# A four-stage transformer kernel: the step orders of its four engines written out anew

## The chip, the cores and the metric

The kernel runs on the 8 cores of one Trainium2 chip. Every core runs the same program on its own half of one of four sequences, and no core waits for another. The metric is the device time of one execution in microseconds (us), that of the slowest core.

## The reference

x has 4 sequences of 1024 tokens with 128 channels, in fp32. Four sublayers follow each other, each as `x = x + layernorm(f(layernorm(x)))`:

```python
# 1 linear attention, 16 heads of 8: q, k = elu(.)+1
kv = jnp.cumsum(k[..., :, None] * v[..., None, :], axis=2)
o = jnp.einsum('bhnd,bhnde->bhne', q, kv)          # then @ Wo.T + bo
# 2 mixture of experts: 16 experts of 64, best 2 by softmax, and one shared
z = jnp.einsum('te,teh,ehd->td', cw, h, W2); ys = gated(xf @ Ws1) @ Ws2
# 3 state-space layer: rms norm, skip and input product, causal convolution of 4 taps, silu,
#   delta = softplus(...), B and C of 16 states each, then for every token
h = A_bar * h + (d_l * x_l)[:, :, None] * B_l[:, None, :]
y_l = jnp.einsum('ben,bn->be', h, C_l)             # then + x*W_D, * silu(skip), @ out_w.T, + resid
# 4 mixture of experts: 8 experts of 341, best 2
out = jnp.einsum('ne,enc->nc', route, sum over h of silu(h1) * h2 @ w3)
```

The matmuls of the experts are made in three passes of split operands (`split_product`), so that they keep fp32's precision.

## The kernel before

Each core has 1024 tokens as 8 tiles of 128. Its own half are tiles 4 to 7; tiles 0 to 3 are the tokens before them (zeros on the even cores), which the running sums need. Attention and the first MoE work on both groups of four tiles, the later stages give results for the second group alone.

The stages, in the order of time:

- Attention, tile by tile. ScalarE normalizes (`normalize`), TensorE transposes (`zT`), projects (`qkv`), VectorE makes the features (`feature`), GpSimd the products of key and value (`kv`), TensorE their running sums (`sums`), VectorE multiplies with the query (`query`) and reduces (`output_row`), TensorE transposes and adds the state of the tiles before (`oT`) and projects (`y`). `end(0,g,0)` takes the statistics of the result, `end(0,g,1)` adds it to x and takes those of x.
- MoE 0: for group g and block k of 128 hidden units, TensorE makes gate and up (`block`, six passes), ScalarE the silu, VectorE the product (`product`) and its routing weight (`weigh`), for which TensorE spreads a row of weights over the partitions (`row`), and TensorE the down product (`down`). `route` is the choice of experts, small steps on VectorE. The weights' low parts are made ahead by `split` on ScalarE (L758) and then on GpSimd (L664).
- The state-space layer. `sprep(g, part)` prepares group g: normalize (0), transpose and carry over (1, GpSimd's part is L623), copy (2, L844), input product and convolution (3 and 4; for g = 1 TensorE's L1608), silu (4), the product for delta, B and C (5, L1616), copies of it (6, 7), the product for delta (7, L1623), softplus (8 to 11). `skip` is the skip product (L1631) and its silu.
- The entry states: the first group is not scanned, its 16 end states are sums. For state n ScalarE makes the power (`power`, L927), GpSimd multiplies it with delta x (`weigh_power`, L633), TensorE spreads row B n (`B`, L1636), and VectorE multiplies and sums (`gather`, L1311). For n = 0, 3, 6, 9 VectorE's `weigh_row` (L1322) takes GpSimd's place.
- The scan of the second group. For state n ScalarE makes the decay (L939) and copies B (L948) and in part C (L958), GpSimd the input (`input`, L645), VectorE scans two halves (`scan`, L1337) and multiplies by C (`output`, L1346; for five states GpSimd, L656), TensorE adds up (`add`, L1646). Then `gate` (L1354), `out`, `residual` and the stage's end.
- MoE 1, on tiles 4 to 7, with 22 blocks.

Nothing plans at run time or build time. Each compute engine's steps stand in a list, `ORDER['act']` (ScalarE), `ORDER['dve']` (VectorE), `ORDER['pe']` (TensorE) and `ORDER['pool']` (GpSimd), and the engine's function for a step issues its waits and its instructions. An engine takes its list strictly in order: a step whose wait is open holds all behind it. SyncE's list of transfers is a fixed piece of code (L497 to L518). Waits are on semaphores that count how often a step was done, so each step waits for the same events wherever it stands. Buffers are rings of two to four, and a step that fills one waits for the last reader of what was there. Those that the argument uses are short:

```python
# ScalarE, sprep part 2
act.wait_ge(MAM["ln_transposed"], g + 1)
act.wait_ge(MAM["carry_ready"], g + 1)
# GpSimd, weigh_power
pool.wait_ge(MAM["power_ready"], 2 * n + 2)
if due(n - 2):
    pool.wait_ge(MAM["half_gathered"], 2 * (n - 2))
# TensorE, B of group 0, kk = n
pe.wait_ge(MAM["half_gathered"], 2 * (kk - 1))
# VectorE, weigh_row
dve.wait_ge(MAM["b_spread"], n + 1)
# TensorE, sprep part 7, second half
pe.wait_ge(MAM["bc_part_ready"], g + 1)   # from VectorE's sprep part 6
```

## Time and profile before

| | us |
|---|---|
| median of 2 runs | 291.08 (290.73 to 291.43) |
| the profiled execution, its own time | 288.49 |
| its span, slowest core (core 5) | 286.4 |
| spans of the eight cores | 283.8 to 286.4 |
| busy: TensorE, VectorE, ScalarE, GpSimd | 239.0, 212.8, 156.1, 145.7 |

The trace is that of one execution, on its slowest core. Each row of a timeline gives the start in us, how long it took, engine, line, operation, tiles and shapes, the number of instructions merged into it, and in brackets how long the engine had been idle before it and what ended that. PE is TensorE, DVE VectorE, ACT ScalarE, POOL GpSimd. A wait on an engine costs time only where that engine, or what it releases, sets the end of the stage.

### The profile page before, as it was taken

How to read it: one execution, taken by the hardware profiler on the slowest of the kernel's cores; microseconds unless marked ns; L12 is line 12 of the kernel's file. 1: busy time of each engine (PE TensorE's matmuls, PEld its weight loads, DVE VectorE, ACT ScalarE, POOL GpSimd, SP SyncE). 2: the span in 40 equal slices, each digit the busy share in tenths (PEclk: the TensorE clock that was granted, in tenths of full speed). 3: DMA queues.
4: the chain of work that ended last, by engine and by line, in shares of the span. 5: the costliest groups of instructions: out<-in, count | busy, mean ns of one | idle time of the engine just before them, and what ended most of it. 6: DMA issues, size and time to landing. Idle time of an engine off the chain costs nothing.

```text
span 286.4 us, 3223 instructions; the slowest of 8 cores (283.8 to 286.4 us)
## 1 busy us (share of the span) xinstructions
PE 239.0 (83%) x821; PEld 131.3 (46%) x821; DVE 212.8 (74%) x472; ACT 156.1 (54%) x332; POOL 145.7 (51%) x135
## 2 busy tenths in 40 slices
PE   1989879999999999696752499787889899999990
PEld 0446545756575534342211145333344666566740
DVE  5257878996896779867897999999936566555544
ACT  2266565648355482799994677577503732333411
POOL 4176956034112003594997999989684110422202
PEclk9999999999999999997655579799999999999996
DMA  3880000000000007000000000000000002222101
GB/s 74 227 247 3 5 0 1 2 0 1 0 0 3 0 0 248 2 0 0 0 1 0 1 0 0 0 0 0 2 0 0 2 2 82 82 82 82 30 0 37
DMA packets 6471, 8.73 MB, mean 30 GB/s; under 512 B 2163, under 2 KB 5043, under 8 KB 6454
## 3 DMA queue, kind: packets, MB, share of 16 engines
q1 hardware_dynamic: 6454, 8.53, 10.4%
q8 instruction: 7, 0.11, 0.2%
q14 instruction: 10, 0.08, 0.1%
HBM read 8.27 MB, written 0.26 MB: 30 GB/s over the span
## 4 chain that ended last, share of the span: by engine, by line
PE 48%; DVE 20%; ACT 11%; POOL 8%; issue 8%; DMA 3%; SPq 1%; POOLq 0%; DVEq 0%; ACTq 0%
PE PS L1536 11%; DVE mh L1337 6%; PE PS L1458 6%; PE PS L1462 6%; PE PS L1459 6%; PE PS L1397 5%; PE PS L1646 4%; ACT mpow L927 3%; DMA X<-in_x 3%; DVE mP L1346 2%; PE PS L1520 2%; POOL mdB L633 2%; DVE X L1042 2%; POOL mdB L645 2%; DVE bnx L1002 2%
## 5 line engine op out<-in xcount | busy, mean ns | idle before, releaser
L1636 PE MATMUL PS<-mparts,pickr 128*128 128x512 f32 x48 | 27.3, 638 | 22.3 <-DVE mdB L1311 13.3
L800 ACT ACTIVATE silu<-PS 128x512 f32<-128x512 f32 x40 | 23.4, 594 | 31.7 <-PE PS L1462 30.9
L664 POOL TENSOR_TENSOR wsplit<-raw,wsplit 128x256 fp32r<-128x256 f32 x31 | 21.9, 730 | 35.5 <-ACT wsplit L758 35.5
L1337 DVE TENSOR_TENSOR_SCAN mh<-PS,entry,mdB 128x512 f32<-128x512 f32 x32 | 38.3, 1261 | 1.3 <-POOL mdB L645 1.3
L645 POOL TENSOR_TENSOR mdB<-mdx,ys 128x1024 f32<-128x1024 f32 x16 | 37.5, 2360 | 2.6 <-DVE mdx L1290 1.4
L1536 PE MATMUL PS<-hidden,raw 128*128 128x512 f32 x80 | 38.2, 596 | 0.0
L1458 PE MATMUL PS<-z,wsplit 128*128 128x512 f32 x80 | 37.1, 464 | 0.1
L1214 DVE TENSOR_TENSOR hidden<-PS,silu 128x512 f32<-128x512 f32 x40 | 27.1, 685 | 12.7 <-PE PS L1462 7.4
L1223 DVE TENSOR_TENSOR hidden<-PS,hidden 128x512 f32<-128x512 f32 x38 | 25.5, 686 | 14.2 <-PE PS L1520 14.2
L1646 PE MATMUL PS<-mP,ident 128*128 128x512 f32 x64 | 30.6, 618 | 2.4 <-DVE mP L1346 2.4
L633 POOL TENSOR_TENSOR mdB<-mpow,mdx 128x1024 f32<-128x1024 f32 x12 | 28.0, 2360 | 7.5 <-ACT mpow L927 7.5
L1459 PE MATMUL PS<-z,wsplit 128*128 128x512 f32 x80 | 31.6, 395 | 0.0
L1462 PE MATMUL PS<-z,wsplit 128*128 128x512 f32 x80 | 31.6, 395 | 0.0
L939 ACT ACTIVATE PS<-mdl,aneg 128x512 f32<-128x512 f32 x32 | 21.9, 691 | 14.9 <-DVE mh L1337 14.7
L1386 PE MATMUL PS<-onesb 128*128 128x512 bf16 x93 | 23.9, 415 | 5.8 <-DMA carry<-in_carry 5.8
L1636 PEld LDWEIGHTS PS<-mparts,pickr 128*128 128x128 f32 x48 | 10.8, 233 | 38.8 <-DVE mdB L1311 17.1
L535 POOL TENSOR_TENSOR vx<-mvy,eps 128x4 f32<-128x4 f32 (+1 forms) x8 | 1.6, 197 | 49.0 <-DVE mvy L1028 49.0
L1311 DVE SCALAR_TENSOR_TENSOR mdB<-PS,mdB 128x512 f32<-128x512 f32 x32 | 20.5, 687 | 7.5 <-POOL mdB L633 6.8
L1536 PEld LDWEIGHTS PS<-hidden,raw 128*128 128x128 f32 x80 | 14.9, 191 | 12.2 <-issue 7.8
L1646 PEld LDWEIGHTS PS<-mP,ident 128*128 128x128 f32 x64 | 12.8, 202 | 16.4 <-issue 11.8
L601 POOL TENSOR_TENSOR akv<-aphi,av 128x1024 f32<-128x1024 f32 x8 | 15.6, 1950 | 9.2 <-DVE aphi L1086 9.2
L1458 PEld LDWEIGHTS PS<-z,wsplit 128*128 128x128 f32 x80 | 15.1, 189 | 7.2 <-issue 2.7
(187 smaller groups left out, 452.2 us busy)
## 6 DMA issues: line engine op xcount, KB each, us to landing
raw<-in_wm SPq DMA_DIRECT2D x10, 576.0 KB, 5.7
wtaps<-in_taps_wide SPq DMA_DIRECT2D x1, 512.0 KB, 4.3
X<-in_x SPq DMA_DIRECT2D x1, 256.0 KB, 7.5
out_x<-X SPq DMA_DIRECT2D x2, 128.0 KB, 1.9
X<-in_x SPq DMA_DIRECT2D x1, 192.0 KB, 3.3
wqkv<-in_wqkv SPq DMA_DIRECT2D x1, 192.0 KB, 3.8
raw<-in_wm SPq DMA_DIRECT2D x1, 192.0 KB, 2.3
wskip<-in_wskip SPq DMA_DIRECT2D x1, 128.0 KB, 4.4
```

Of the source, the lines that this page charges most:

```text
L633: pool.tensor_tensor(mdB[:, n % 3], mpow[:, j % DECAYS], mdx[:, 0], ALU.mult)\
L645: pool.tensor_tensor(mdB[:, kk % 3], mdx[:, 1], mBs[n % 2].rearrange("p (o t) -> p o t", o=1).to_broadcast([P, 2, GW]), ALU.mult).then_inc ...
L1214: dve.tensor_tensor(buf["hidden"][:, kk % HIDDEN, :], bank(M_UP[kk % 2]), buf["silu"][:, kk % 2, :], ALU.mult)\
L1223: dve.tensor_tensor(h, bank(M_ROW), h, ALU.mult).then_inc(f["weighted_ready"], 1)
L1337: dve.tensor_tensor_scan(mh[:, n % 3, h, :], bank(S_DEC[h]), mdB[:, kk % 3, h, :], entry[:, h, n:n + 1], ALU.mult, ALU.add).then_inc(MAM[" ...
L1386: mm(bank(k), onesb[:, :], onesb[:, :].rearrange("p (o t) -> p o t", o=1).to_broadcast([P, 4, P]), start=True, stop=True)
L1458: mm(dst, w[0], x[:, 0], start=start, stop=False)
L1459: mm(dst, w[1], x[:, 0], start=False, stop=False)
L1462: return mm(dst, w[0], x[:, 1], start=False, stop=stop)
L1536: mm(bank(M_SUM), raw[:, s, b, 2, :], buf["hidden"][:, kk % HIDDEN, :], start=(k == 0), stop=(k == B - 1))\
L1636: return mm(bank(k), pickr[:, j:j + 1].to_broadcast([P, P]), mparts[:, g, :], start=True, stop=True)
L1646: r = mm(bank(S_SUM[h]), ident[:, :], mP[:, weighed_slot(n), h, :], start=False, stop=(n == ADDED[-1]))
```

## The change

The four lists are written out anew. No step is added or taken away, and no function, buffer, semaphore or transfer is changed. Most of the steps keep their neighbours; the lists of ScalarE, TensorE and GpSimd are changed in every stage, that of VectorE up to gather 11 and in MoE 1. The diff, cut to the places that the prediction speaks of:

```diff
 ORDER = {
     'act': [
...
-        ('split', 0, 1), ('features', 2), ('qT', 1), ('zT', 4), ('split', 0, 2), ('split', 0, 3), ('split', 0, 4),
...
-        ('const', 0), ('qT', 4), ('result', 0), ('normalize', 7), ('zT', 7), ('features', 6), ('split', 0, 8),
-        ('oT', 4), ('qT', 5), ('qT', 6), ('features', 7), ('moe_norm', 0, 0), ('prep', 0, 0, 0), ('prep', 0, 0, 1),
-        ('oT', 5), ('qT', 7), ('const', 1), ('oT', 6), ('silu', 0, 0, 0), ('silu', 0, 0, 1), ('silu', 0, 0, 2),
...
-        ('sprep', 1, 0), ('sprep', 1, 2), ('power', 0), ('power', 1), ('power', 2), ('power', 3), ('split', 1, 0),
-        ('split', 1, 1), ('split', 1, 2), ('power', 4), ('power', 5), ('sprep', 1, 4), ('skip',), ('power', 6),
-        ('power', 7), ('power', 8), ('sprep', 1, 7), ('sprep', 1, 6), ('power', 9), ('power', 10), ('power', 11),
-        ('power', 12), ('power', 13), ('sprep', 1, 8), ('power', 14), ('sprep', 1, 9), ('power', 15), ('split', 1, 3),
-        ('B', 0), ('decay', 0), ('B', 1), ('B', 2), ('decay', 1), ('B', 3), ('decay', 2), ('B', 4), ('B', 5),
-        ('decay', 3), ('split', 1, 4), ('C', 2), ('B', 6), ('decay', 4), ('decay', 5), ('split', 1, 5),
...
-        ('B', 14), ('decay', 13), ('B', 15), ('C', 11), ('decay', 14), ('residual',), ('decay', 15), ('C', 14),
...
+        ('qT', 1), ('split', 0, 2), ('normalize', 4), ('const', 0), ('features', 3), ('normalize', 5),
...
+        ('features', 6), ('result', 0), ('oT', 4), ('split', 0, 4), ('qT', 5), ('split', 0, 5), ('qT', 6),
+        ('const', 1), ('features', 7), ('split', 0, 6), ('split', 0, 7), ('moe_norm', 0, 0), ('split', 0, 8),
+        ('prep', 0, 0, 0), ('oT', 5), ('qT', 7), ('prep', 0, 0, 1), ('silu', 0, 0, 0), ('oT', 6), ('silu', 0, 0, 1),
...
+        ('moe_result', 0, 1), ('sprep', 1, 0), ('sprep', 1, 2), ('power', 0), ('power', 1), ('power', 2),
+        ('split', 1, 0), ('split', 1, 1), ('power', 3), ('power', 4), ('power', 5), ('skip',), ('sprep', 1, 4),
+        ('power', 6), ('power', 7), ('sprep', 1, 7), ('sprep', 1, 6), ('power', 8), ('power', 9), ('power', 10),
+        ('power', 11), ('power', 12), ('power', 13), ('sprep', 1, 8), ('power', 14), ('sprep', 1, 9), ('power', 15),
+        ('B', 0), ('decay', 0), ('B', 1), ('B', 2), ('decay', 1), ('B', 3), ('C', 2), ('decay', 2), ('B', 4), ('B', 5),
+        ('decay', 3), ('residual',), ('decay', 4), ('B', 6), ('B', 7), ('split', 1, 2), ('split', 1, 3),
...
     'dve': [
-        ('shift', 2), ('feature', 0), ('mask', 0), ('feature', 1), ('query', 0), ('output_row', 0), ('feature', 2),
...
-        ('output_row', 2), ('query', 3), ('output_row', 3), ('feature', 5), ('query', 4), ('end', 0, 0, 0),
-        ('mask', 3), ('output_row', 4), ('end', 0, 0, 1), ('feature', 6), ('mask', 4), ('query', 5), ('feature', 7),
...
+        ('feature', 0), ('shift', 2), ('mask', 0), ('feature', 1), ('query', 0), ('feature', 2), ('output_row', 0),
...
+        ('mask', 2), ('query', 3), ('mask', 3), ('output_row', 3), ('feature', 5), ('query', 4), ('end', 0, 0, 0),
+        ('output_row', 4), ('feature', 6), ('end', 0, 0, 1), ('mask', 4), ('query', 5), ('mask', 5), ('feature', 7),
...
-        ('sprep', 0, 3), ('weigh', 0, 1, 5), ('product', 0, 1, 7), ('weigh', 0, 1, 6), ('sprep', 0, 6),
-        ('weigh', 0, 1, 7), ('product', 0, 1, 8), ('sprep', 0, 8), ('sprep', 0, 9), ('end', 1, 1, 0), ('sprep', 0, 10),
-        ('end', 1, 1, 1), ('sprep', 0, 11), ('suffix',), ('weigh_row', 0), ('gather', 0), ('gather', 1), ('gather', 2),
-        ('weigh_row', 3), ('gather', 3), ('gather', 4), ('gather', 5), ('weigh_row', 6), ('gather', 6), ('gather', 7),
-        ('sprep', 1, 6), ('gather', 8), ('weigh_row', 9), ('gather', 9), ('gather', 10), ('gather', 11),
...
+        ('sprep', 0, 3), ('weigh', 0, 1, 5), ('product', 0, 1, 7), ('product', 0, 1, 8), ('sprep', 0, 6),
+        ('weigh', 0, 1, 6), ('weigh', 0, 1, 7), ('sprep', 0, 8), ('sprep', 0, 9), ('end', 1, 1, 0), ('sprep', 0, 10),
+        ('end', 1, 1, 1), ('sprep', 0, 11), ('suffix',), ('weigh_row', 0), ('gather', 0), ('gather', 1),
+        ('weigh_row', 3), ('gather', 2), ('gather', 3), ('gather', 4), ('gather', 5), ('weigh_row', 6), ('gather', 6),
+        ('sprep', 1, 6), ('gather', 7), ('weigh_row', 9), ('gather', 8), ('gather', 9), ('gather', 10), ('gather', 11),
...
     'pe': [
...
-        ('oT', 2), ('state', 3), ('sums', 4), ('oT', 3), ('y', 2), ('zT', 6), ('y', 3), ('qT', 4), ('qT', 5),
-        ('qkv', 6), ('oT', 4), ('zT', 7), ('state', 4), ('sums', 5), ('qT', 6), ('y', 4), ('qkv', 7), ('state', 5),
-        ('sums', 6), ('prep', 0, 0, 0), ('qT', 7), ('state', 6), ('oT', 5), ('prep', 0, 0, 1), ('sums', 7), ('oT', 6),
...
+        ('y', 1), ('zT', 6), ('oT', 2), ('sums', 4), ('oT', 3), ('qT', 4), ('zT', 7), ('y', 2), ('y', 3), ('qkv', 6),
+        ('state', 4), ('oT', 4), ('qT', 5), ('qT', 6), ('sums', 5), ('y', 4), ('qkv', 7), ('state', 5), ('sums', 6),
+        ('qT', 7), ('oT', 5), ('prep', 0, 0, 0), ('state', 6), ('prep', 0, 0, 1), ('sums', 7), ('block', 0, 0, 0),
...
-        ('sprep', 1, 1), ('sprep', 1, 3), ('B', 0, 2), ('sprep', 1, 4), ('B', 0, 3), ('skip',), ('B', 0, 4),
-        ('B', 0, 5), ('B', 0, 6), ('sprep', 1, 5), ('B', 0, 7), ('B', 0, 8), ('B', 0, 9), ('sprep', 1, 7),
...
+        ('result', 0, 1), ('warm', 2, 7, 2), ('warm', 3, 7, 2), ('warm', 32, 7, 2), ('sprep', 1, 1), ('skip',),
+        ('sprep', 1, 3), ('B', 0, 2), ('B', 0, 3), ('sprep', 1, 4), ('B', 0, 4), ('B', 0, 5), ('sprep', 1, 5),
+        ('B', 0, 6), ('B', 0, 7), ('sprep', 1, 7), ('B', 0, 8), ('B', 0, 9), ('B', 0, 10), ('B', 0, 11), ('B', 0, 12),
...
     'pool': [
...
-        ('split', 0, 2), ('split', 0, 3), ('split', 0, 4), ('split', 0, 5), ('kv', 5), ('deviation', 0, 0, 0),
-        ('deviation', 0, 0, 1), ('kv', 6), ('kv', 7), ('split', 0, 6), ('split', 0, 7), ('prep', 0, 0, 0),
-        ('deviation', 0, 1, 0), ('split', 0, 8), ('deviation', 0, 1, 1), ('prep', 0, 1, 0), ('taps',),
-        ('deviation', 1, 0, 0), ('scales', 0), ('sprep', 0, 1), ('sprep', 1, 1), ('deviation', 1, 1, 0), ('scales', 1),
-        ('residual',), ('weigh_power', 1), ('weigh_power', 2), ('weigh_power', 4), ('weigh_power', 5),
...
-        ('split', 1, 0), ('output', 5), ('input', 9), ('input', 10), ('input', 11), ('output', 8), ('input', 12),
-        ('input', 13), ('input', 14), ('output', 11), ('input', 15), ('split', 1, 1), ('output', 14), ('split', 1, 2),
...
+        ('kv', 4), ('split', 0, 3), ('kv', 5), ('deviation', 0, 0, 0), ('split', 0, 4), ('kv', 6),
+        ('deviation', 0, 0, 1), ('kv', 7), ('split', 0, 5), ('split', 0, 6), ('split', 0, 7), ('prep', 0, 0, 0),
+        ('deviation', 0, 1, 0), ('deviation', 0, 1, 1), ('sprep', 0, 1), ('split', 0, 8), ('taps',), ('prep', 0, 1, 0),
+        ('deviation', 1, 0, 0), ('scales', 0), ('deviation', 1, 1, 0), ('scales', 1), ('residual',), ('sprep', 1, 1),
+        ('weigh_power', 1), ('weigh_power', 2), ('weigh_power', 4), ('weigh_power', 5), ('split', 1, 0),
...
+        ('input', 14), ('output', 11), ('input', 15), ('split', 1, 1), ('split', 1, 2), ('split', 1, 3),
+        ('split', 1, 4), ('output', 14), ('split', 1, 5), ('split', 1, 6), ('split', 1, 7), ('split', 1, 8),
```

## Rows read from the trace of the kernel before

**Rows 1.** Windows of time, core 5: length, then each engine's busy us (instructions), clock, DMA.

```profile
17.20:58.40 41.20, 37.16 (x168) 23.33 (x168) 33.82 (x81) 25.13 (x87) 24.11 (x24) 1.00 0.10 24
58.40:107.40 49.00, 48.87 (x179) 28.62 (x180) 38.90 (x108) 28.39 (x53) 9.65 (x16) 1.00 0.00 1
...
118.30:157.50 39.20, 25.70 (x46) 10.94 (x47) 30.41 (x78) 35.13 (x59) 30.34 (x13) 0.69 0.00 1
157.50:211.90 54.40, 42.99 (x97) 19.47 (x96) 50.41 (x43) 32.97 (x58) 50.48 (x26) 0.87 0.00 0
...
224.70:278.30 53.60, 53.50 (x193) 33.51 (x193) 32.17 (x65) 19.25 (x39) 10.22 (x15) 1.00 0.16 48
```

**Rows 2.** Timeline of TensorE in attention, rows that begin after a wait.

```profile
35.85 0.32 PE L1376 MATMUL PS<-biasb,onesb 128*128 128x384 bf16 x1 [1.22 <-ACT aqT L713]
...
43.10 1.98 PE L1397 MATMUL PS<-akv,tri 128*128 128x512 f32 x4 [0.97 <-POOL akv L601]
...
46.99 1.04 PE L1488 MATMUL PS<-wg,zf 128*128 128x16 f32 x8 [0.49 <-ACT z L769]
...
58.44 0.39 PE L1520 MATMUL PS<-cwT,wide 96*128 96x512 bf16 x1 [0.69 <-ACT cwT L792]
```

**Rows 3.** Timeline of VectorE at the start of attention.

```profile
13.47 0.87 DVE L1002 BATCH_NORM_STATS2 bnx<-X 128x6 f32<-128x128 f32 x4 [5.55 <-DMA X<-in_x]
...
14.67 0.39 DVE L1086 SCALAR_TENSOR_TENSOR aphi<-PS,aex 128x256 f32<-128x256 f32 x1
```

**Rows 4.** Timeline of ScalarE there: the exponential of tile 0.

```profile
13.39 0.42 ACT L738 ACTIVATE aex<-amn 128x256 f32<-128x256 f32 x1
```

**Rows 5.** Timeline of VectorE in the middle of attention.

```profile
34.45 0.89 DVE L1024 BATCH_NORM_STATS2 bny<-PS 128x6 f32<-128x128 f32 x4
...
35.79 0.17 DVE L1033 TENSOR_SCALAR mvn<-mvy 128x4 f32<-128x4 f32 x1
...
40.21 1.22 DVE L1095 TENSOR_TENSOR aprod<-PS,aphi 128x1024 f32<-128x1024 f32 x1
```

**Rows 6.** Timeline of GpSimd there: key-value product 6.

```profile
41.10 1.95 POOL L601 TENSOR_TENSOR akv<-aphi,av 128x1024 f32<-128x1024 f32 x1
```

**Rows 7.** Timeline of TensorE at the end of MoE 0: the last transposes.

```profile
106.73 0.66 PE L1453 MATMUL PS<-ident,yT 128*128 128x128 f32 x4
```

**Rows 8.** Timeline of VectorE there: statistics of MoE 0's result.

```profile
107.70 0.88 DVE L1024 BATCH_NORM_STATS2 bny<-PS 128x6 f32<-128x128 f32 x4
```

**Rows 9.** Timeline of GpSimd from 84 to 150 us.

```profile
93.43 0.19 POOL L623 TENSOR_TENSOR mxn<-mxn,carry 128x3 f32<-128x3 f32 x1 [5.92 <-PE PS L1600]
...
117.94 0.23 POOL L571 TENSOR_TENSOR mr<-mt,RS 128x4 f32<-128x4 f32 x1
...
134.26 13.95 POOL L633 TENSOR_TENSOR mdB<-mpow,mdx 128x1024 f32<-128x1024 f32 x6 [3.92 <-ACT mpow L927]
148.88 2.37 POOL L633 TENSOR_TENSOR mdB<-mpow,mdx 128x1024 f32<-128x1024 f32 x1 [0.68 <-ACT mpow L927]
```

**Rows 10.** Timeline of ScalarE from 116 to 130 us.

```profile
117.75 0.69 ACT L844 ACTIVATE mxn<-PS,nw 128x512 f32<-128x512 f32 x1 [0.75 <-PE PS L1453]
...
123.24 1.01 ACT L758 ACTIVATE wsplit<-raw 128x256 fp32r<-128x256 f32 x3
...
128.01 1.27 ACT L863 ACTIVATE mxs<-PS,cb 128x512 f32<-128x512 f32 x2
```

**Rows 11.** Timeline of TensorE from 117 to 160 us.

```profile
122.26 3.61 PE L1608 MATMUL PS<-mxn,wtaps 128*128 128x512 f32 x8
...
138.02 0.79 PE L1636 MATMUL PS<-mparts,pickr 128*128 128x512 f32 x1 [2.84 <-DVE mdB L1311]
138.74 3.78 PE L1623 MATMUL PS<-md,wd 64*128 64x512 f32 x4
```

**Rows 12.** Timeline of VectorE there: weigh_row 9.

```profile
140.20 1.22 DVE L1322 TENSOR_TENSOR mdB<-PS,mdx 128x1024 f32<-128x1024 f32 x1
```

**Rows 13.** Windows for TensorE alone: length, busy (instructions), granted clock, DMA share, GB/s.

```profile
138.00:140.00 2.00, 1.98 (x3) 0.50 0.00 0
```

164 lines of the change are left out of this document (83 added, 81 removed), and 12 rows, old and new, of the table ORDER.

## The prediction

> **What bounds the kernel now.** I read the stage windows first, then the timelines of the single engines around the places that the diff touches, because a new order can gain only where the engine that sets a stage's end waits. The stage windows [rows 1] give five verdicts. In both MoE stages TensorE is busy 48.87 of 49.00 us and 53.50 of 53.60: no order of the same matmuls shortens these 102.6 us. In the scan VectorE is busy 50.41 us of 54.40, without the 3.8 us at its end in which it waits for the last sums: it has next to no idle time, and its own list of scans and outputs is untouched. In attention TensorE has 41.20 - 37.16 = 4.04 us of idle time, and in the stage of powers and gathers ScalarE is busy 35.13 of 39.20. So the order can pay in attention, and it can pay or cost between 107 and 157 us.
>
> **Attention.** Its idle time is a few waits [rows 2]: 1.22 us for a copied query, 0.97 for a key-value product, 0.49 for the copied input of the gate, and 0.69 for the copied weights before the first routing row; some short ones make up the rest. Three edits bear on them.
> VectorE's feature 0 now precedes the statistics of the last four tiles, which wait 5.55 us for a transfer of x and then push feature 0 to 14.67 [rows 3]. Its last input, ScalarE's exponential, is there by 13.8 [rows 4], so everything behind it can start up to 0.8 us sooner. Followed step by step with the durations of the rows (1.95 us for a key-value product, 1.98 for its running sums, 1.22 for a query product and as much for the reduction behind it [rows 2, 5, 6]), the lead stays 0.7 to 0.8 us up to tile 3.
> In the middle it shrinks. Output row 4 now stands behind the first part of end(0,0), 1.5 us from its first statistics to the negated mean [rows 5], and TensorE has oT 4 ahead of sums 5. It would reach oT 4 near 35.0 and wait until VectorE is through at 37.0. That is 1.9 us in place of the 1.22 above.
> Then it grows. Feature 6 now precedes end(0,0,1), so product 6 on GpSimd starts at 38.9 instead of 41.10 [rows 6], behind one more split. Sums 6 starts at 41.3 for 43.10 [rows 2], held by query 5. The gate's matmuls start at 46.0 for 46.99, as ScalarE's copy waits for the transposes behind oT 5. Constants 1 move from 49 us to a wait of ScalarE near 38.7; their loads have long landed. From the gate to the routing weights VectorE has the same list of work, so the first routing row comes at 57.5 for 58.44 [rows 2]. I take **-0.9 us**; bounds are 0 (all of it lost at oT 4) and -4.0 (every wait of the stage gone).
>
> **The MoE stages.** TensorE has the same matmuls and stays full, so what is moved in them is worth nothing. The cover is its own list: where a weighing comes late it has a block of six passes to issue. If that fails, one routing handshake shows, about 0.7 us of weighing. At the end of the first one, VectorE's product 8 is moved ahead of weighing 6. The end step can then start with TensorE's last transpose, 106.73 + 0.66 = 107.39 [rows 7], instead of 107.70 [rows 8]: **-0.2 us**. The second MoE stage is entered at the same time, since its logits of the second half wait for ScalarE's copy anyway. Its loads on SyncE keep their counts of waits, and downs 2 and 5 that release them shift by under one block.
>
> **A small step on GpSimd.** sprep(1,1), 0.19 us of work that puts the carry before the second group's input, ran at 93.43 [rows 9], in a hole of 5.92 us. It moves behind `residual`, whose last instruction starts at 117.94 and takes 0.23. ScalarE's copy of the transposed input (L844) waits for it and started at 117.75 [rows 10]. It would now start at 118.5: **+0.75 us**, with the two ScalarE powers, both convolutions and the skip product queued behind it. GpSimd has nothing to wait for in that stretch, so I see no other end than this.
>
> **Powers and gathers.** ScalarE runs without a hole from the copy to power 14, which it ends at 148.8, when GpSimd's product 14 starts [rows 9]. One split fewer stands in that chain (three took 1.01 us [rows 10]): **-0.34**. The one that stood after power 15 was covered by a wait, worth nothing. GpSimd's split(1,0) moves into its hole of 3.92 us [rows 9], also nothing. In the scan its four splits before output 14 take 2.8 us where one of 0.7 and 2.29 us of waiting stood, so they just fit.
> TensorE: the skip product, four passes, goes ahead of the convolutions, and rows B 2 and B 3 stand between them. B 3 has to wait for gather 1, near 125.5. The second convolution (eight passes, 3.61 us [rows 11]) then ends at 129.3 to 130.0, not 125.9. ScalarE needs it for its second silu, which was at 128.6 [rows 10] and comes at 130.05, with 0.41 us of delay and the skip's silus of 1.09 us now ahead of it. It is just in time: 0.
> VectorE is where it turns. sprep(1,6) now stands before gather 7, and weigh_row 9 before gather 8. weigh_row 9 needs row B 9. In TensorE's new list B 8 and B 9 stand behind sprep(1,7), whose second half waits for that very sprep(1,6). Rows of before: B 9 alone at 138.02, the four passes of L1623 from 138.74 in 3.78 us [rows 11], weigh_row 9 at 140.20 [rows 12]. Worked out: B 6 lands at 134.5 behind the product of L1616, weigh_row 6 and gather 6 end at 137.1, sprep(1,6) at 137.8, gather 7 at 139.0. TensorE's second half then takes two passes of 0.85 us at the low clock, B 8 and B 9 0.43 each: B 9 lands at 140.4 to 140.9. weigh_row 9 (1.2 us), then gather 8 ends at 142.9 to 143.3. Product 11 on GpSimd waits for gather 8, where it before ran in a row of six of 2.33 us each [rows 9]; products 11, 12 and 13 end at 149.8 to 150.4, and product 14 starts then and not at the 148.88 + 0.75 - 0.34 = 149.3 of ScalarE's chain: **+0.8 us** (0.5 to 1.1). The lower bound is 0, product 11 never held; the upper one is gather 8 a further pass or two late, 1.9.
> The clock decides part of this. From 138 to 140 the granted clock is 0.50, 1.2 GHz [rows 13], after 2.84 us in which TensorE waited [rows 11]. At 2.4 GHz a pass takes 0.43 us as in L1608, sprep(1,7) and the rows end 1 us sooner, and the term is 0.
> The Trainium skill says in "TensorE: Matmul & The Clock Gate", Part 1, that the low clock is the idle state and activity releases the full one. By that rule the busier list could win the full clock here, for 290.4 in all; the trace agrees so far as the fall after the wait goes.
>
> **Scan.** VectorE is the bound and its list stays, so only a late operand can count. `residual` (four copies on ScalarE) moves from between decays 14 and 15 to between decays 3 and 4, where copies and a split leave. C 2 goes ahead of decay 2. Both fit to within 0.1 us. Sums that TensorE adds start earlier. I take 0, with up to +1.
>
> **Sum.** -0.9 - 0.2 + 0.75 - 0.34 + 0.8 = +0.1 us against the profiled execution's own 288.49 (span 286.4). The median of the two runs shown, 291.08, is 2.6 us above that, and a forecast of a median goes by it: **291.2 us**, no change.
>
> **Rivals.** (1) Faster: attention gives 2.5 us, and row B 9 comes at the full clock so that weigh_row 9 holds nothing. For it: 4.04 us of idle time are there, and my walk strings together some sixty steps, so that a query product or a sum a few tenths off would move its waits. Against: output row 4 depends on VectorE, whose list is plainly longer there. 291.1 - 2.5 - 0.2 + 0.4 = 288.8. (2) Slower, one mechanism: the second convolution runs at the low clock. TensorE's hole before L1608 grows by 0.75 us, and the convolution starts 3.5 us later; at 0.86 a pass it takes 6.9 us from 125.75 and ends at 132.6. ScalarE's second silu waits 2.6 us and with it every power behind; it decides from an end later than 130.1. On top of the carry and gather terms, with a later row 9: 291.1 - 0.9 - 0.2 + 0.4 + 2.6 + 0.9 = 293.9. Against: the window from 118.3 on has eight busy passes at full clock first. (3) Nothing at all moves because every moved step was covered: 291.1, which I count with the forecast.
>
> **Numbers.** Forecast with (3) 0.55, rival 1 0.22, rival 2 0.17, anything else 0.06. The range 288.3 to 293.7 takes in rival 1 and nearly all of rival 2. Two per cent, which is about what a measurement of this kernel tells from no change, is 5.8 us: below 285.3 would need more than all of attention's idle time, above 296.9 two mishaps of rival 2's size. Faster 0.03, same 0.93, slower 0.04.
>
> **What would show it.** L844 released by GpSimd at about 0.75 us behind the transposes; a wait of VectorE for TensorE before weigh_row 9, and GpSimd's six products broken into two and four; oT 4 waiting for L1112 for over 1 us; the first routing row about 1 us earlier; MoE stages of 49.0 and 53.6 us. I would be wrong if attention's TensorE idle time fell under 2 us, if the second MoE stage or the scan changed its length by over 1 us, or if L844 were not held.

## The result: half a per cent faster

The changed kernel takes 288.72 us (median of 43 executions, 287.41 to 292.88); the kernel before, timed beside it in 42 executions, 290.62. The ratio is 0.9947, 95% interval 0.993 to 0.9965: 1.5 us, more than the measurement's own uncertainty and less than two per cent. The forecast was no change, 291.2. In some executions one or both dies (groups of four cores) are granted a TensorE clock under 0.9 on average and the time is some 3 per cent longer; the ratios leave these out, the core spans below are of undisturbed dies alone, and e10, e12, e14 and e16 have too few undisturbed executions for a ratio.

The page of the changed kernel's profiled execution, 288.53 us, says little by itself. The busy times are within 2 us of those of before:

```profile
span 286.5 us, 3223 instructions; the slowest of 8 cores (283.5 to 286.5 us)
PE 237.0 (83%) x821; PEld 130.5 (46%) x821; DVE 213.3 (74%) x472; ACT 156.5 (55%) x332; POOL 145.4 (51%) x135
PE 56%; DVE 16%; POOL 9%; ACT 9%; issue 7%; DMA 1%; SPq 0%; POOLq 0%; DVEq 0%; ACTq 0%
```

Even the span is the same as before, 286.5 for 286.4. A single profiled execution does not show the gain. What does show something is the length of each stage, taken on all eight cores of a trace between the same instruction of both kernels (medians over the cores; in brackets lowest and highest where they differ):

| stage, from and to | before | after | difference |
|---|---|---|---|
| start to the first prefix sums (L1397) | 15.4 [14.7, 17.2] | 15.2 [14.1, 16.3] | see below |
| to the first routing row (L1520) | 41.20 | 40.77 | -0.43 |
| to zs of the second layer norm, second half (L829) | 56.91 | 56.40 | -0.51 |
| to GpSimd's weigh_power 14 (L633) | 33.53 | 34.7 [34.6, 35.4] | +1.0 to +1.9 |
| to `gate` (L1354) | 63.03 [63.0, 63.8] | 63.1 [63.0, 64.1] | 0 to +1.0 |
| to the last router logits (L1488) | 12.64 | 12.79 | +0.15 |
| to the last down product (L1536) | 53.18 | 52.99 | -0.19 |
| to the end | 8.67 | 8.67 | 0 |

From the first prefix sums to the end the changed kernel is not faster at all: it takes 269.3 us or more on every core, and 270.8 to 271.1 on three, against 269.2 on most cores of before. So in these two traces the gain lies ahead of the first prefix sums. What the later stages win, the stage of powers gives back.

Here is the start in the changed kernel. Timeline of VectorE, core 5: start, duration, engine, line, operation, tiles, shapes, count, and in brackets the idle time before it and what ended it.

```profile
7.51 0.32 DVE L1006 BATCH_NORM_AGGREGATE MV<-bnx 128x2 f32<-128x6 f32 x3
12.80 0.42 DVE L1086 SCALAR_TENSOR_TENSOR aphi<-PS,aex 128x256 f32<-128x256 f32 x1 [4.97 <-ACT aex L738]
13.14 0.86 DVE L1002 BATCH_NORM_STATS2 bnx<-X 128x6 f32<-128x128 f32 x4
```

Feature 0 (L1086) now goes the moment ScalarE's exponential is there. In [rows 3] the same engine waited 5.55 us for the last x tiles, and feature 0 stood behind them. Part of the earlier start is not the order's: the exponential itself ended at 13.81 us there and at 12.77 here.

The middle of attention and the exit of MoE 0, TensorE, core 5; the waits of [rows 2] and [rows 7] have become these:

```profile
35.73 0.49 PE L1420 MATMUL PS<-ident,ao 128*128 128x128 f32 x2 [1.48 <-DVE ao L1112]
39.83 1.96 PE L1397 MATMUL PS<-akv,tri 128*128 128x512 f32 x4 [0.31 <-DVE aprod L1095]
44.66 1.03 PE L1488 MATMUL PS<-wg,zf 128*128 128x16 f32 x8 [1.04 <-ACT z L769]
56.16 0.39 PE L1520 MATMUL PS<-cwT,wide 96*128 96x512 bf16 x1 [0.69 <-ACT cwT L792]
...
104.21 0.66 PE L1453 MATMUL PS<-ident,yT 128*128 128x128 f32 x4 [0.22 <-ACT yT L807]
```

Between the first sums and the first routing row, and between that row and the last transposes of MoE 0, TensorE has as many matmuls as before. Windows of the change, then MoE 0 of before (the first window of before is in [rows 1]), in the columns of [rows 1]:

```profile
15.39:56.15 40.76, 36.59 (x168) 23.95 (x168) 33.82 (x81) 26.08 (x88) 24.04 (x24) 1.00 0.12 37
56.16:104.20 48.04, 47.82 (x174) 27.91 (x174) 38.79 (x108) 27.14 (x51) 9.46 (x15) 1.00 0.00 1
```

```profile
58.44:106.72 48.28, 48.19 (x174) 28.03 (x174) 38.18 (x106) 27.67 (x52) 9.65 (x16) 1.00 0.00 1
```

Its idle time did not fall: 4.17 us for 4.04 in attention, 0.22 for 0.09 in MoE 0. What fell is the busy time of the same matmuls, by 0.57 and 0.37 us. In another order of neighbours they take a little less time; why is not found.

And the place that got longer. First ScalarE and GpSimd behind the second layer norm, then GpSimd's weighings, to be laid beside [rows 9] and [rows 10]:

```profile
115.61 0.69 ACT L844 ACTIVATE mxn<-PS,nw 128x512 f32<-128x512 f32 x1 [1.41 <-POOL mxn L623]
...
115.14 0.23 POOL L571 TENSOR_TENSOR mr<-mt,RS 128x4 f32<-128x4 f32 x1
115.33 0.19 POOL L623 TENSOR_TENSOR mxn<-mxn,carry 128x3 f32<-128x3 f32 x1
118.89 7.00 POOL L633 TENSOR_TENSOR mdB<-mpow,mdx 128x1024 f32<-128x1024 f32 x3 [3.37 <-ACT mpow L927]
127.83 2.37 POOL L633 TENSOR_TENSOR mdB<-mpow,mdx 128x1024 f32<-128x1024 f32 x1 [1.94 <-DVE mdB L1311]
...
133.29 6.99 POOL L633 TENSOR_TENSOR mdB<-mpow,mdx 128x1024 f32<-128x1024 f32 x3 [2.41 <-ACT mpow L927]
140.54 7.00 POOL L633 TENSOR_TENSOR mdB<-mpow,mdx 128x1024 f32<-128x1024 f32 x3 [0.26 <-DVE mdB L1311]
147.91 2.36 POOL L633 TENSOR_TENSOR mdB<-mpow,mdx 128x1024 f32<-128x1024 f32 x1 [0.37 <-ACT mpow L927]
```

ScalarE's copy waits 1.41 us for the carry where it waited 0.75 for the transposes, and GpSimd's rows of four and six weighings are broken into three, one, three and three. (On core 3, at full clock, the four stay together.) VectorE's weigh_row 9, which by the lists can wait only for row B 9, waits 0.94 us here and 1.8 to 2.2 on the five cores without the long low stretch told of below:

```profile
137.93 1.22 DVE L1322 TENSOR_TENSOR mdB<-PS,mdx 128x1024 f32<-128x1024 f32 x1 [0.94 <-issue]
```

### The profile page after: what moved, and what is told of

The parts are those of the page before. It is cut to its first block, busy times and chain, and to the rows that moved or that the text cites. A ratio compares the mean times of both kernels' runs of the same rounds, so it can differ in the third digit from the quotient of the medians.

```text
span 286.5 us, 3223 instructions; the slowest of 8 cores (283.5 to 286.5 us)
## 1 busy us (share of the span) xinstructions
PE 237.0 (83%) x821; PEld 130.5 (46%) x821; DVE 213.3 (74%) x472; ACT 156.5 (55%) x332; POOL 145.4 (51%) x135
## 4 chain that ended last, share of the span: by engine, by line
PE 56%; DVE 16%; POOL 9%; ACT 9%; issue 7%; DMA 1%; SPq 0%; POOLq 0%; DVEq 0%; ACTq 0%
PE PS L1536 12%; DVE mh L1337 7%; PE PS L1458 7%; PE PS L1459 6%; PE PS L1462 6%; PE PS L1646 4%; PE PS L1397 3%; PE PS L1608 3%; PE PS L1520 2%; PE PS L1386 2%; POOL mdB L633 2%; ACT mpow L927 2%; POOL RS L537 1%; POOL akv L601 1%; PE PS L1631 1%
## 5 line engine op out<-in xcount | busy, mean ns | idle before, releaser
L1536 PE MATMUL PS<-hidden,raw 128*128 128x512 f32 x80 | 38.0, 594 | 0.0
L1223 DVE TENSOR_TENSOR hidden<-PS,hidden 128x512 f32<-128x512 f32 x38 | 25.9, 688 | 14.1 <-PE PS L1520 13.9
L633 POOL TENSOR_TENSOR mdB<-mpow,mdx 128x1024 f32<-128x1024 f32 x12 | 28.1, 2361 | 8.4 <-ACT mpow L927 6.1
L1386 PE MATMUL PS<-onesb 128*128 128x512 bf16 x93 | 22.9, 403 | 5.7 <-DMA carry<-in_carry 5.7
L1536 PEld LDWEIGHTS PS<-hidden,raw 128*128 128x128 f32 x80 | 14.9, 190 | 12.0 <-issue 8.5
L601 POOL TENSOR_TENSOR akv<-aphi,av 128x1024 f32<-128x1024 f32 x8 | 15.6, 1952 | 8.3 <-DVE aphi L1086 8.3
L1646 PEld LDWEIGHTS PS<-mP,ident 128*128 128x128 f32 x64 | 12.5, 197 | 15.4 <-issue 12.0
L1458 PEld LDWEIGHTS PS<-z,wsplit 128*128 128x128 f32 x80 | 15.2, 190 | 6.5 <-issue 3.5
```

The costliest lines, as they stand in the source:

```text
L633: pool.tensor_tensor(mdB[:, n % 3], mpow[:, j % DECAYS], mdx[:, 0], ALU.mult)\
L1223: dve.tensor_tensor(h, bank(M_ROW), h, ALU.mult).then_inc(f["weighted_ready"], 1)
L1386: mm(bank(k), onesb[:, :], onesb[:, :].rearrange("p (o t) -> p o t", o=1).to_broadcast([P, 4, P]), start=True, stop=True)
L1458: mm(dst, w[0], x[:, 0], start=start, stop=False)
L1536: mm(bank(M_SUM), raw[:, s, b, 2, :], buf["hidden"][:, kk % HIDDEN, :], start=(k == 0), stop=(k == B - 1))\
L1646: r = mm(bank(S_SUM[h]), ident[:, :], mP[:, weighed_slot(n), h, :], start=False, stop=(n == ADDED[-1]))
```

## The experiments

Three theories. **A**: the gain is the start; the last x tiles land at a time that differs between cores and executions, feature 0 no longer waits for them, and the slowest of eight cores sets the time. **B**: the gain is the shorter middle of attention and MoE 0. **C**: no part has a gain of its own. All kernels differ from one of the two by lines of the order alone, but for four in which a load is moved. "Before" is timed beside each.

The time is that of the slowest of eight cores. So two things are given for a kernel: the ratio of its time to that of before, and the mean span of one core.

**Taking the orders apart.** Four kernels.

e1_start_only, on the kernel before:

```diff
     'dve': [
-        ('shift', 2), ('feature', 0), ('mask', 0), ...
+        ('feature', 0), ('shift', 2), ('mask', 0), ...
```

> The kernel before with one exchange: feature 0 stands ahead of shift 2 on VectorE, nothing else moves. Theory A (the gain of the change is the start: in the trace of before VectorE's first shift waits for the last x tiles, which land between 10.6 and 13.4 us depending on the core, and feature 0 stands behind it; the slowest core sets the time): 1.3 to 1.9 us faster, near 289.0, and the first prefix sums (L1397) at 15.4 instead of 17.2 us on a core whose last x tile lands late. Theory B (the gain comes from attention's middle and MoE 0, which got 0.9 us shorter between the first sums and the second layer norm's input): 0 to 0.3 us faster. Theory C (no part has a gain of its own; the 1.5 us are how the start of the launch and the clock fell): within 0.4 us of before.

e2_start_undone is the changed kernel with the same two steps the old way round.

> The changed kernel with that one exchange taken back: shift 2 first, feature 0 behind it. Theory A: the gain is gone, 290.3 to 291.0, level with before. Theory B: still 1.2 to 1.5 us faster than before. Theory C: within 0.4 us of the changed kernel, that is about 1.5 us faster than before or whatever the changed kernel does on this chip.

e3_first_half_new has the changed kernel's lists up to the end of MoE 0 (ScalarE up to `('power', 2)`, VectorE to `('sprep', 0, 11)`, TensorE to `('result', 0, 1)`, GpSimd to `('scales', 0)`) and the old ones behind; e4_second_half_new is the other way round.

> The new orders of all four engines up to the end of MoE 0, the old ones behind it. The stage between the second zs and weigh_power 14, which was 1.0 to 1.9 us longer in the changed kernel, has its old order. Theory A: start gain 1.5 to 1.9 and 0.9 from the middle, nothing given back: 2.4 to 2.8 us faster, near 288.0. Theory B: 1.5 to 2.4 us faster. Both say that the stage from zs to weigh_power 14 is 33.5 us again. Theory C: no different from the changed kernel.

> The old orders up to the end of MoE 0, the new ones behind it. Theories A and B alike: slower than before by what the changed kernel gives back in its second half, 0.8 to 1.5 us, near 291.7, with 34.6 to 35.4 us between the second zs and weigh_power 14. Theory C: within 0.4 us of before.

| kernel | ratio to before, 95% interval | in us | mean core span | spans of 287 us or more |
|---|---|---|---|---|
| before | 1 | 0 | 286.1 (556 cores) | 31% |
| all new (the change, and e17) | 0.9947 (0.993 to 0.9965) | -1.5 | 285.1 (404) | 6% |
| e1, start alone (and e10) | 0.9956 (0.9884 to 1.0028) | -1.3, unclear | 285.2 (56) | 5% |
| e2, all new but the start | 1.0008 (0.9979 to 1.0037) | +0.2 | 286.4 (92) | 32% |
| e3, first half new | 0.9907 (0.9871 to 0.9943) | -2.7 | 284.1 (88) | 1% |
| e4, second half new | 1.004 (0.9998 to 1.0081) | +1.2 | 287.4 (72) | 62% |

The ratios add up, each uncertain by 0.5 to 1.2 us (e1's by 2), and the mean spans, uncertain by 0.1 to 0.4, say the same more sharply. Without the start's exchange the gain is gone: the start is worth 1.7 us of the time and 1.3 us of a mean core. Alone, on the order of before, it brings a mean core 0.9 us. Of the rest, the second half costs 1.2 by either measure, and the first half's remainder brings 0.9 to 1.0, which is what the stages say (0.43 + 0.51). Theory C falls, theory B explains less than what the second half gives back. The trace of e1 shows the mechanism. Two cores whose last x tiles land at the same late time, 14.6 us; timelines of VectorE and TensorE, first with shift 2 ahead (e4, core 5), then with feature 0 ahead (e1, core 5):

```profile
14.64 0.87 DVE L1002 BATCH_NORM_STATS2 bnx<-X 128x6 f32<-128x128 f32 x4 [6.73 <-DMA X<-in_x]
...
15.85 0.39 DVE L1086 SCALAR_TENSOR_TENSOR aphi<-PS,aex 128x256 f32<-128x256 f32 x1
18.97 2.14 PE L1397 MATMUL PS<-akv,tri 128*128 128x512 f32 x4
```

```profile
13.23 0.42 DVE L1086 SCALAR_TENSOR_TENSOR aphi<-PS,aex 128x256 f32<-128x256 f32 x1 [5.05 <-ACT aex L738]
14.63 0.87 DVE L1002 BATCH_NORM_STATS2 bnx<-X 128x6 f32<-128x128 f32 x4 [0.98 <-DMA X<-in_x]
15.83 1.96 PE L1397 MATMUL PS<-akv,tri 128*128 128x512 f32 x4 [0.27 <-POOL akv L601]
```

The last row of each is TensorE's: the first prefix sums start at 18.97 us in the one and at 15.83 in the other.

**The start again, and on the fastest kernel.** e10_start_only_again is e1's kernel. e13_best_shift_first is the kernel e9, told of below, with shift 2 first.

> The same kernel as in the first experiment (the one before with feature 0 ahead of shift 2), timed anew, since only a few of its executions could be compared. Theory A (the start is the gain): 1.3 to 1.9 us faster, ratio 0.9935 to 0.9955, and no core whose first prefix sums come more than 11.2 us after the first normalization (L700), however late its last x tile lands. If the start is worth little, the ratio is 0.998 or more.

> The fastest kernel so far (new orders up to the end of MoE 0 and in MoE 1, old ones between) with shift 2 ahead of feature 0 again. Theory A: it loses 1.3 to 1.9 us, from 0.988 to 0.993 to 0.9945 of before; what is left is the 0.94 us of attention and MoE 0 and the 0.19 us of MoE 1. Theory B (the start is worth little and the middle is the gain): it stays at 0.988 to 0.990.

e10 gave no ratio. In its trace no core has its first prefix sums more than 10.8 us behind the first normalization, though one has its landing at 14.0 us. e13: ratio 0.9975 (0.9911 to 1.0039) where e9 has 0.9877, so it loses what A says or more, with a wide interval; the mean core span says it better, 285.2 us (88 cores) for the 283.9 of e9's order (124 cores, with e19), 1.4 us. Its slowest core landed its tiles at 13.7 and had its first sums at 17.55. Over all traces with the load in its usual place, the first prefix sums of the slowest of the eight cores came at 17.0, 17.2, 17.6 and 19.0 us with shift 2 first (four kernels), and at 15.1 to 16.7, mean 15.9, with feature 0 first (twelve kernels). Over single cores the median differs by 0.4 us (15.6 and 15.2) and the mean by 0.8; 8 of 32 cores come at 16.5 or later with shift 2 first, 1 of 96 with feature 0 first. It is a gain of the cores with a late landing, and the slowest of eight is mostly one of these.

**Making the landing later, or earlier.** In e14 and e15 the load of the last x tiles is issued behind 576 KB of weights, in e16 ahead of a group of constants.

```diff
             consts(2)
-            tokens(2)
             for c in range(PIECES[0]):
                 piece(0, c)
+                if c == 0:
+                    tokens(2)
```

```diff
+            tokens(2)
             consts(2)
-            tokens(2)
```

> The kernel before with the load of the last four x tiles issued behind the first 576 KB of expert weights instead of ahead of them, so that the tiles land later on every core (16 us and not 10.6 to 13.4). Theory A (shift 2 ahead of feature 0 hands the landing time on to everything behind): first prefix sums 3.8 us behind the landing on every core, 3 to 5 us slower than before. If the late landing is hidden, less than 1 us slower.

> The changed kernel with the same late load. Theory A: the first prefix sums stay at 10 to 11 us after the first normalization whatever the landing; VectorE waits in shift 2 only behind feature 0, so that later steps lose 1 to 2 us where the tiles land at 16 us: 1 to 3 us slower than the changed kernel, and 2 us or more ahead of the kernel before with the late load (against 1.5 us with the normal one). If the order at the start is worth nothing, both lose the same.

> The kernel before, its orders untouched, with the load of the last four x tiles issued ahead of the third group of constants (tri, heads, wo; 192 KB) instead of behind it, so that the tiles land 1 to 2 us earlier. Theory A: what the exchange of feature 0 and shift 2 brought, this brings too, since the landing no longer ends last: no core's first prefix sums behind 11.2 us after the first normalization, 1.0 to 1.8 us faster than before. If the start's gain was not the landing, it stays within 0.5 us of before.

> The changed kernel itself on this chip, beside the three others: 1.5 us faster than before (0.993 to 0.9965).

With the late load the tiles land at 14.2 to 15.9 us (e14) and 13.7 to 15.7 (e15). Timeline of VectorE, e14 core 0, then e15 core 2 (all lines are one higher in these two kernels):

```profile
15.95 0.88 DVE L1003 BATCH_NORM_STATS2 bnx<-X 128x6 f32<-128x128 f32 x4 [8.00 <-DMA X<-in_x]
16.86 0.38 DVE L1007 BATCH_NORM_AGGREGATE MV<-bnx 128x2 f32<-128x6 f32 x4
17.16 0.39 DVE L1087 SCALAR_TENSOR_TENSOR aphi<-PS,aex 128x256 f32<-128x256 f32 x1
```

```profile
12.57 0.42 DVE L1087 SCALAR_TENSOR_TENSOR aphi<-PS,aex 128x256 f32<-128x256 f32 x1 [4.41 <-ACT aex L739]
14.45 0.87 DVE L1003 BATCH_NORM_STATS2 bnx<-X 128x6 f32<-128x128 f32 x4 [1.45 <-DMA X<-in_x]
```

With the old order the first sums come 3.8 to 4.4 us behind the landing, 13.1 to 15.4 behind the first normalization; with the new one 9.4 to 10.7 behind the normalization, whatever the landing. On undisturbed cores of the two traces the spans are 289.1 to 290.9 with the old order and 285.5 to 290.1 with the new one. The mean core spans are 289.1 (8 cores only) and 287.2 (80): the late landing costs the old order some 3 us and the new one 2.1. The two are 1.9 us apart, and 1.0 with the load in its usual place. With the old order a low clock comes with the late start: in all eight cores of e14 TensorE is at 1.2 GHz for 3.4 or 6.8 us from 15 to 18 us on, and the stage behind the first sums takes 41.5 to 42.6 us and not 41.2. The new order isn't free of the landing: from the first sums to the routing row three of the undisturbed cores take 41.6 to 41.9 us where 40.77 is usual, since, by the list, feature 1 stands behind the shift. The other three took 43.3 to 44.5; that is another effect, below. e15's time, 1.0025 of before (0.9981 to 1.007), is 2.3 to 2.5 us above the changed kernel's two ratios, within what was expected. With the early load (e16) the tiles land at 9.1 to 9.7, and VectorE has the shift behind it long before the exponential, core 5:

```profile
9.57 0.87 DVE L1002 BATCH_NORM_STATS2 bnx<-X 128x6 f32<-128x128 f32 x4 [1.95 <-DMA X<-in_x]
...
13.64 0.42 DVE L1086 SCALAR_TENSOR_TENSOR aphi<-PS,aex 128x256 f32<-128x256 f32 x1 [2.78 <-ACT aex L738]
```

So the old order loses its loss when the landing is early: no first sums more than 11.2 us behind the normalization. It has no ratio, but the mean core span of its undisturbed dies is 284.6 us (12 cores), 1.6 less than that of before on this chip (64 cores), as expected: moving the landing does what moving feature 0 does, with the lists untouched. e17, the changed kernel once more, has 0.9938 (0.9888 to 0.9989), as on the first chip.

**What the second half gives back.** Four more kernels, and two on another chip.

e5_carry_early puts one step of GpSimd back:

```diff
     'pool': [
-        ('deviation', 1, 1, 0), ('scales', 1), ('residual',), ('sprep', 1, 1),
+        ('sprep', 1, 1), ('deviation', 1, 1, 0), ('scales', 1), ('residual',),
```

> The changed kernel with one step put back on GpSimd: sprep(1,1), the carries of the token shift, stands ahead of deviation(1,1,0) again and no longer behind `residual`. Theory A (the late carry holds the second layer norm's transposes): second zs to the copy of lnT 1 (L844) back from 3.05 to 2.40 us, zs to weigh_power 14 from 34.6 to 33.9 to 34.0, and where TensorE's idle stretch ahead of the skip product is shorter the clock's low stretch there is 3.4 and not 6.8 us on the cores that showed 35.3; 0.6 to 1.3 us faster than the changed kernel. Rival (the transposes then wait for something else that ends as late, or the weigh_power chain has slack for it): no part of the 0.65 us arrives at weigh_power 14, same time as the changed kernel.

e7_power_stage_as_before has the old order of the carries, skip product, convolutions, powers and gathers on all four engines; e8_gather_as_before on VectorE alone:

```diff
-  ('weigh_row', 3), ('gather', 2), ... ('sprep', 1, 6), ('gather', 7), ('weigh_row', 9), ('gather', 8),
+  ('gather', 2), ('weigh_row', 3), ... ('gather', 7), ('sprep', 1, 6), ('gather', 8), ('weigh_row', 9),
```

> The changed kernel with the whole stage between MoE 0 and the scans in the old order on all four engines (carries, skip product, first convolution, powers, gathers), the scans and MoE 1 in the new one. Theory A: zs to weigh_power 14 is 33.5 us, the time near that of the first half new and the rest old, 0.993 to 0.989 of before. Rival (the stage's new order feeds the scans better, so that what it takes it gives back): the stage from weigh_power 14 to `gate` grows by 0.5 us or more and the time stays at 0.995 of before.

> The changed kernel with VectorE's order alone put back in that stage: weigh_row 3 behind gather 2, sprep(1,6) behind gather 7, weigh_row 9 behind gather 8. Theory A' (VectorE's two early weigh_rows wait and hold the gathers behind them): weigh_power 7 to 14 back from 15.1 to 14.6 us, 0.4 us faster than the changed kernel. Rival (TensorE's or ScalarE's order of the same stage costs it): weigh_power 7 to 14 stays at 15.1 us and the time at that of the changed kernel.

e9_best_halves is e3 with the changed kernel's order in MoE 1.

> The new orders up to the end of MoE 0, the old ones for the power stage, the scans and the gate, the new ones again for MoE 1's experts. What the stages of the two traces add up to: as with the first half new alone, and 0.19 us less between the last router logits and the last down product (52.99 for 53.18): 0.990 of before, 2.5 to 3.0 us faster. If the stages don't add, it is no faster than the changed kernel (0.995).

e11_act_stage_as_before and e12_pe_stage_as_before are like e8 for ScalarE's and for TensorE's list:

```diff
-  ('split', 1, 0), ('split', 1, 1), ('power', 3), ('power', 4), ('power', 5), ('skip',), ('sprep', 1, 4),
-  ('power', 6), ('power', 7), ('sprep', 1, 7), ('sprep', 1, 6), ('power', 8),
+  ('power', 3), ('split', 1, 0), ('split', 1, 1), ('split', 1, 2), ('power', 4), ('power', 5),
+  ('sprep', 1, 4), ('skip',), ('power', 6), ('power', 7), ('power', 8), ('sprep', 1, 7), ('sprep', 1, 6),
```

```diff
-  ('skip',), ('sprep', 1, 3), ('B', 0, 2), ('B', 0, 3), ('sprep', 1, 4), ... ('sprep', 1, 7), ('B', 0, 8), ('B', 0, 9),
+  ('sprep', 1, 3), ('B', 0, 2), ('sprep', 1, 4), ('B', 0, 3), ('skip',), ... ('B', 0, 8), ('B', 0, 9), ('sprep', 1, 7),
```

> The changed kernel with ScalarE's order alone put back between the powers and power 15: power 3 ahead of split(1,0), the split(1,2) in its old place, sprep(1,4) ahead of the skip's copy, power 8 ahead of sprep(1,7). VectorE's and TensorE's orders stay new. If ScalarE's order carries the other 0.4 us of that stage: weigh_power 7 to 14 back from 15.1 to 14.6 us and 0.4 us faster. If TensorE's does: 15.1 us or more, no faster, and slower by the split's 0.3 us.

> The changed kernel with TensorE's order alone put back there: the skip product behind the row products B 2 and 3 and not ahead of them, sprep(1,5) behind B 6, sprep(1,7) behind B 9. If TensorE's early skip product is what delays the row products and with them the powers: weigh_power 7 to 14 back to 14.6 us, 0.4 us faster, and fewer cores with two low-clock stretches there. If ScalarE's order does: 15.1 us, no faster.

| kernel | ratio to before | mean core span | zs to weigh_power 14, eight cores |
|---|---|---|---|
| the change | 0.9947 | 285.1 | 34.6 to 35.4 |
| e5, carry early | 0.9904 (0.9869 to 0.9939) | 284.5 | 33.5 to 33.9 |
| e7, all four lists old | 0.9907 (0.9874 to 0.9939) | 284.4 | 33.5 |
| e8, VectorE's old | 0.9978 (0.995 to 1.0007) | 286.4 | 35.2 to 36.8 |
| e11, ScalarE's old | 0.998 (0.9903 to 1.0057) | 288.2 | 36.4 to 38.6 |
| e12, TensorE's old | none | 287.2 | 35.1 to 38.0 |
| e9, best halves | 0.9877 (0.9842 to 0.9912) | 283.9 | 33.5 |

The carry is nearly the whole loss of that stage: with it early, the new order is within 0.4 us of the old one. A mean core gets back 0.6 us (0.4 to 0.9), which is the wait. By the two ratios it is 1.2 us, on two chips and uncertain by more than 1 us. What the trace shows beyond the wait is the clock. Windows of TensorE in the changed kernel, core 5, then core 2; length, busy (instructions), granted clock, DMA share, GB/s:

```profile
113.00:115.38 2.38, 0.66 (x4) 1.00 0.00 0
115.38:122.20 6.82, 5.85 (x7) 0.50 0.01 2
122.20:135.80 13.60, 11.16 (x28) 1.00 0.00 0
```

```profile
116.00:122.00 6.00, 5.36 (x14) 1.00 0.01 3
```

and in e5, core 7:

```profile
117.28:120.69 3.41, 3.41 (x5) 0.50 0.02 5
120.69:124.00 3.31, 3.31 (x10) 1.00 0.00 0
```

TensorE idles 1.44 us for the late copy of L844 ahead of the skip product, and 0.78 where the carry is early. On three cores of eight (five of eight in e17) the clock then stays at 1.2 GHz for 6.8 us, and the stage takes 35.3 us or more; in e5 no core shows more than 3.4 us of it. The skip product's four passes take 3.78 us there, and 1.99 on a core that keeps the full clock, core 5 and core 3 of the change:

```profile
116.35 3.78 PE L1631 MATMUL PS<-mxn,wskip 128*128 128x512 f32 x4 [1.44 <-ACT mxn L844]
```

```profile
116.20 1.99 PE L1631 MATMUL PS<-mxn,wskip 128*128 128x512 f32 x4 [1.44 <-ACT mxn L844]
```

The Trainium skill says in "TensorE: Matmul & The Clock Gate", under "Loop structure matters more than you think": "Whether your matmuls stay warm is determined by **your loop nest**". The trace agrees in part: TensorE's list is the same in e5 and in the change, and a small step of another engine lengthened its wait; and with one list and the same wait of 1.44 us, three cores of the change had the long low stretch, three a short one of 3.4 us and two none. Over all traces the long stretch is there on 24 of 60 undisturbed cores with the late carry and on 6 of 84 with the early one. The late carry isn't the only way to it: e1, with the old order, has the long stretch and 34.8 us on four cores.

The expectations of e8, e11 and e12 all missed, since each had the stage as long as in the change or 0.4 us shorter: putting back one engine's old list makes it longer, by 0.5 us at the median (e8) and by up to 4 us (e11), whichever the engine. The new lists of VectorE, ScalarE and TensorE fit each other. e11's timeline of VectorE and ScalarE, core 0:

```profile
135.38 0.70 DVE L1241 TENSOR_TENSOR mparts<-PS,mparts 32x512 fp32r<-32x512 f32 x1 [2.29 <-ACT md L868]
140.42 1.23 DVE L1322 TENSOR_TENSOR mdB<-PS,mdx 128x1024 f32<-128x1024 f32 x1 [3.00 <-issue]
...
127.63 0.69 ACT L863 ACTIVATE mxs<-PS,cb 128x512 f32<-128x512 f32 x1 [2.01 <-PE PS L1608]
```

The silu (L863) waits for the convolution that TensorE's new list has late, VectorE's early sprep(1,6) waits for ScalarE's copy behind it, and weigh_row 9 (L1322) for row B 9. For that row the profile names no releaser; TensorE's product L1623 began at 135.40 us, took 3.78 us at 1.2 GHz, and the rows B 8 and B 9 behind it ended at 140.3.

**A cost in the scans.** e7 and e9 differ only in the lists between the gathers and MoE 1 (new in e7, old in e9). Their ratios, 0.9907 and 0.9877, are too uncertain to tell them apart; their mean core spans differ by 0.5 us (0.1 to 0.9). Windows of TensorE late in the scan, changed kernel, core 5 and core 2, and GpSimd's output 14 in between, core 5:

```profile
200.71:204.12 3.41, 3.41 (x6) 0.50 0.02 5
204.12:210.00 5.88, 5.03 (x13) 1.00 0.00 0
```

```profile
200.70:204.10 3.40, 3.28 (x8) 1.00 0.00 0
```

```profile
207.59 2.35 POOL L656 TENSOR_TENSOR mP<-mh,ys 128x1024 f32<-128x1024 f32 x1 [2.37 <-PE PS L1646]
```

Where such a low stretch begins between 198 and 206 us, `gate` comes 63.9 us or more behind weigh_power 14, mostly 64.1. It comes at 64.0 or more on 30 of the 76 undisturbed cores of the ten kernels with the new scan lists, and on 2 of the 68 with the old ones (one each in e10 and e13). That is about 1 us on the core it hits. But half of the cores with the old lists are 0.3 to 0.9 us above the usual 63.0 too, and the mean over all cores differs by 0.2 us only, 63.6 and 63.4.

**The fastest kernel.** e18_best_x_early is e9 with the load moved as in e16; e19_best_again is e9.

> The fastest order (new up to the end of MoE 0 and in MoE 1, old between) with the load of the last four x tiles ahead of the third group of constants. Theory A: with the order new, the landing no longer gates the first sums, so that the early load can only take away what was left of it, 0.8 us on a core whose tiles landed at 14.7 us: 0 to 0.8 us faster than the same order with the load in its old place, 0.985 to 0.988 of before. If the early load costs the constants (tri lands later and the first sums wait for it), it is slower.

> The fastest order so far once more, on this chip and beside the early load: 0.988 of before, 3.0 to 3.6 us faster, if the first measurement of it holds.

e19, the order of e9 on another chip: 0.9905 (0.9871 to 0.9938). e18: 0.9914 (0.989 to 0.9937), above the expected 0.985 to 0.988, and the two ratios don't tell the kernels apart. The mean core spans are 283.6 us (40 cores) and 283.9 (80), a gain of 0.3 (0.1 to 0.5) for the early load; the first sums come at 16.3 us at the latest. The order of e9, new up to the end of MoE 0 and in MoE 1, old between, beats both kernels: 2.8 to 3.6 us faster than before, about twice the change's own gain.

One thing sets the slowest core in e9's trace. Spans and clocks in e9, and TensorE's windows on core 5 and, in the same time, core 3:

```profile
core 3: 284.5 us, clock 0.932
core 4: 284.3 us, clock 0.927
core 5: 286.2 us, clock 0.920
```

```profile
46.14:49.55 3.41, 3.41 (x9) 0.50 0.00 0
```

```profile
46.14:49.55 3.41, 3.41 (x14) 1.00 0.00 0
```

Both cores waited 1.04 us for the gate's input just before; on one the clock fell. Its routing row came 43.93 us behind the first sums, for 40.76. The new attention order shows this on single cores of several kernels (e15 three, e2 two, e5, e7, e9, e11 and e13 one each), the old one on no core of its six kernels (before, e1, e4, e10, e14, e16). What decides on which core it comes was not found.

## Why the prediction was wrong

The sum said +0.1 us and the kernel got 1.5 faster. The step that failed is the size of the attention term: -0.9 was summed and 2.1 us came, most of it at the start. A second, smaller one is the premise that the MoE stages can't get shorter. The terms of the stage of powers came out as summed.

- **Attention, -0.9, "bounds are 0 ... and -4.0".** Measured -2.1: 1.7 for the start (e2 against the change, the interval is about 1 us to either side) and 0.43 behind it. On a mean core the start is 0.9 to 1.4 us. "Everything behind it can start up to 0.8 us sooner" was right for the core of [rows 3, 4]: 3.4 us from the exponential's end to the first sums with the old order, 2.6 with the new. But the metric is the slowest of eight cores over many executions, and one core of one execution was read. In that same trace the last x tiles land at 10.6 to 13.4 us from core to core; in other executions at up to 14.7. A wait for a landing is a spread, and its tail is what the slowest core pays.
- **"In the middle it shrinks ... Then it grows."** So it did: against the first sums, sums 4 and 5 come 0.43 and 0.09 us later than before, sums 6 come 1.44 and the gate's matmuls 0.50 earlier. oT 4 waits 1.48 us for L1112, for a forecast 1.9. The stage as a whole is 0.43 us shorter, where the walk had 0.1 beyond the start. But the term was looked for in TensorE's idle time, and that is 4.17 us for 4.04; it is the same 168 matmuls that take 0.57 us less.
- **"TensorE has the same matmuls and stays full, so what is moved in them is worth nothing."** The end step of MoE 0 does start right behind the last transposes, which gives 0.28 us for the 0.2 summed. But MoE 0 is 0.51 shorter: its 174 matmuls up to the last transposes take 0.37 us less, though TensorE stays full. In the second MoE stage, +0.15 up to the logits and -0.19 behind them, where 0 was summed.
- **The carry, +0.75**: 0.66 us at L844, released by GpSimd, as forecast, and 0.6 on a mean core by e5. Rival 2 named the longer hole and the low clock, but put them on the second convolution, which runs at full clock; the skip product ahead of it is what runs low, on some cores.
- **One split fewer -0.34, row B 9 +0.8**: together +0.46 forecast; weigh_power 1 to 14 is 0.4 to 0.5 longer on cores without the long low stretch, with weigh_row 9 waiting for row B 9 and the six weighings broken, into three and three and not two and four. With the carry early it is 0 to 0.4. The reading that VectorE's new order is a cost is refuted by e8: in the company of the other new lists it saves 0.5 us or more.
- **Scan 0, "with up to +1"**: the length is the same on most cores; the low stretch near 200 us costs 1 us on 30 of 76 cores and 0.2 us in the mean.
- **Rival 1** (-2.5 in attention) gives 288.8 against the measured 288.72. That is luck: it had the gain in the waits of the middle, which did not get shorter, and row B 9 at full clock with nothing held, and neither is so.

Of the 2.5 us between 291.2 and 288.72, 0.5 is before itself: 291.08 in its two runs, 290.62 in 42.

Together, by e2 and e4: -1.7 for the start, -0.43 - 0.51 for the rest of the first half, +1.2 for the second half, -1.4 for the measured -1.5. Within the second half the mean core spans give 0.6 us to the carry (e5) and 0.5 to the scan lists (e7 against e9), 1.1 of the 1.2, each uncertain by 0.3 to 0.4. What stays open is why a matmul takes less time in one order than in another, and on which core the clock falls.
